# One mask of each layer border moved from VectorE to GpSimd, with an affine step placed behind it

**Profile.** How to read it: one execution, slowest core, us unless ns; L and a number is a source line. 1 busy time by engine, 2 the same in 40 slices (tenths; PEclk the granted TensorE clock), 3 DMA queues, 4 the chain that set the end, 5 groups by cost and what they waited for, 6 DMA issues and landing times. The chain is left out here.

```text
span 363.6 us, 5317 instructions; the slowest of 8 cores (358.5 to 363.6 us)
## 1 busy us (share of the span) xinstructions
PE 312.4 (86%) x1778; PEld 216.9 (60%) x1778; DVE 281.0 (77%) x766; ACT 219.5 (60%) x354; POOL 190.7 (52%) x295
## 2 busy tenths in 40 slices
PE   2439978899798779989979968899896999999995
PEld 0437857458367557846836846685582576354484
DVE  3999997677999989868797998885947947936521
ACT  2887477694582266689248225767925754845732
POOL 1416454398426658569842565767998644700000
PEclk9967999999999699999989969999999999999999
DMA  6999312300110000014111000300240000000101
GB/s 172 268 300 294 121 59 60 115 0 2 58 60 0 0 0 3 0 59 134 42 59 58 2 0 0 116 2 0 71 161 2 1 3 0 0 2 0 58 2 58
DMA packets 11436, 21.27 MB, mean 59 GB/s; under 512 B 1425, under 2 KB 8081, under 8 KB 11282
## 3 DMA queue, kind: packets, MB, share of 16 engines
q1 hardware_dynamic: 11120, 20.88, 18.3%
q10 hardware_dynamic: 290, 0.07, 0.1%
HBM read 19.89 MB, written 1.05 MB: 58 GB/s over the span
## 5 line engine op out<-in xcount | busy, mean ns | idle before, releaser
L1207 PE MATMUL agg<-X,prob 128*128 128x257 f32 x288 | 75.0, 415 | 5.4 <-ACT prob L943 5.2
L1207 PEld LDWEIGHTS agg<-X,prob 128*128 128x128 f32 x288 | 58.1, 208 | 17.3 <-ACT prob L943 8.7
L1271 PE MATMUL ff<-w2s,prob 128*128 128x256 f16 x576 | 65.0, 273 | 0.6 <-DVE prob L579 0.6
L336 POOL TENSOR_TENSOR prob<-prob,nbr_t 128x512 f32<-128x512 f32 x40 | 49.5, 1256 | 27.3 <-DVE prob L527 27.3
L1271 PEld LDWEIGHTS ff<-w2s,prob 128*128 128x128 f16 x576 | 56.0, 98 | 8.6 <-DVE prob L579 1.5
L1247 PE MATMUL work<-inT,w1s 128*128 128x512 f16 x192 | 47.6, 388 | 10.1 <-DVE prob L579 7.3
L895 ACT ACTIVATE h<-h,shift,rstd 128x256 f32<-128x256 f32 x48 | 27.9, 599 | 42.6 <-DVE shift L456 42.1
L943 ACT ACTIVATE prob<-prob,s 128x512 f32<-128x512 f32 x48 | 34.0, 718 | 27.1 <-POOL prob L336 25.0
L319 POOL TENSOR_TENSOR var_e<-mv,eps_row 128x1 f32<-128x1 f32 (+1 forms) x66 | 15.0, 227 | 60.0 <-DVE mv L564 21.5
L1247 PE MATMUL agg<-inT,w1s 128*128 128x512 f16 x192 | 44.3, 381 | 0.4 <-DVE prob L579 0.4
L320 POOL TENSOR_TENSOR rstd<-var_e,neg_half 128x1 f32<-128x1 f32 (+1 forms) x66 | 38.2, 579 | 5.2
(11 more groups left out here) (139 smaller groups left out, 566.1 us busy)
## 6 DMA issues: line engine op xcount, KB each, us to landing
chunk<-in_w SPq DMA_DIRECT2D x20, 512.0 KB, 4.5
prob<-in_adj SPq DMA_DIRECT2D x8, 512.0 KB, 13.8
row_s<-in_rows SPq DMA_DIRECT2D x1, 1536.0 KB, 26.8
h<-in_x SPq DMA_DIRECT2D x2, 512.0 KB, 6.1
nbr<-in_x SPq DMA_DIRECT2D x2, 512.0 KB, 4.1
attn_row<-in_attn_rows SPq DMA_DIRECT2D x1, 512.0 KB, 26.5
out<-nbr_t SPq DMA_DIRECT2D x2, 256.0 KB, 2.1
out<-nbr_t SPq DMA_DIRECT2D x4, 128.0 KB, 1.9
```

The costliest lines, as they stand in the source:

```text
L336: pool.tensor_tensor(prob[:, 1 - half, t], prob[:, 1 - half, t], nbr_t[:, t, half * U:(half + 1) * U], ALU.subtract)\
L1207: ins = pe.matmul(sum_bank[half][r][:, 0:D + 1], prob[:, 1 - half, t, r * P:(r + 1) * P], X[:, t, :], start=(t == 0 or bool(near) and t == ...
L1271: ins = pe.matmul(ff[r % 2][:, 0:D], hid[:, k, i, r * P:(r + 1) * P], w2s[:, slot, j, k], start=(k == 0 and i + j == 0), stop=(k == KH - 1 ...
```

**Timings so far.**

| what | value |
|---|---|
| median of 3 runs | 365.13 us (364.38 to 365.25) |
| profiled execution: time, span of the slowest core | 365.41 us, 363.6 us |
| spans of the eight cores | 358.5 to 363.6 us |
| TensorE matmul busy | 312.4 us (86%) |
| VectorE busy | 281.0 us (77%) |
| ScalarE busy | 219.5 us (60%) |
| GpSimd busy | 190.7 us (52%) |
| masks on GpSimd (L336) | 40, mean 1256 ns, 49.5 us; 27.3 us idle ahead of them, ended by VectorE's scores |
| scores on VectorE (L527) | 32 in the largest group, mean 740 ns |

**Task.**

```python
for l in range(attn_w.shape[0]):
    si = x @ attn_w[l, :d]
    sj = x @ attn_w[l, d:]
    scores = si[:, :, None] + sj[:, None, :] + attn_b[l]
    scores = jnp.where(scores >= 0, scores, 0.2 * scores)
    scores = jnp.where(mask, scores, -jnp.inf)
    attn = jax.nn.softmax(scores, axis=-1)
    agg = jnp.einsum('bij,bjd->bid', attn, x)
    h = layernorm(x + agg, g1[l], beta1[l])
    ff = jax.nn.gelu(h @ W1[l] + b1[l], approximate=False) @ W2[l] + b2[l]
    x = layernorm(h + ff, g2[l], beta2[l])
```

**Modification.** In the two units A behind a border, tile 4 is masked by GpSimd in its queue of masks and no longer by VectorE right behind the scores. The affine step of the last row tile (X tile 7) leaves its place ahead of that mask and goes behind it.

```diff
-        DVE_MASKS = [((0,) if l == 0 else (UR,), (2, 4, 7) if l == 0 else (3,))[half] for l in range(L) for half in range(HALVES)]
+        DVE_MASKS = [((0,) if l == 0 else (), (2, 4, 7) if l == 0 else (3,))[half] for l in range(L) for half in range(HALVES)]
...
                 for t in range(UR if l else 0, NT):
                     mask(A, t)
+                    if l and t == UR:
+                        affine(A - 1, UR - 1)
                     if l == 0 and t == 2:
                         own_edge(NT - 1)
...
                         for do, r in ((power, 0), (mask, 0), (power, 1), (affine, 0), (power, 2), (mask, 1), (power, 3), (mask, 2),
-                                      (affine, 1), (affine, 2), (mask, 3), (affine, 3)):
+                                      (affine, 1), (affine, 2), (mask, 3)):
```

**Effect.** Change in run time: -0.26%.

The change took 364.08 us against 365.19 us (medians of 20 runs each); the ratio is 0.9974, interval 0.9964 to 0.9985, or 0.95 us less (0.55 to 1.3). In a second series, beside the experiments and on one chip, it was 0.9995 (0.9983 to 1.0008). The two do not agree, which is taken up at the end.

The account below looks back on a forecast made before the run. VectorE's run-up to unit B was taken to bound the borders, with the gain capped by tile 5's sums on TensorE. Between 0.7 us gain (0.35 us a border) and nothing, it forecast 364.9 us, range 363.9 to 366.2 us.

Parts of the forecast that it names:

- the likeliest case: Whole kernel: between a gain of 0.7 us and nothing, 364.9 us; chance of staying within 0.3% was 0.72.
- the gain is capped on TensorE: Second border: tile 5's sums run until about 228.02 us ahead of the guard's spreading, so only 0.54 us idle is winnable.
- 0.35 us a border: Both borders: gain left from TensorE's 0.54 us idle time after GpSimd's later masks; 0.7 us in all.
- GpSimd's later masks: Masks of tiles 5 and 6 begin about 0.5 us later; tile 5's exponential and sums come 0.15 to 0.2 us later.
- what the mask cost: VectorE's run-up to unit B: removing the mask takes out 0.69 us at each border, at most 1.4 us.
- The collision that takes everything back: First row maximum reading two SBUF tiles meets GpSimd's affine step; one more 0.7 us delay takes back VectorE's gain.
- two full collisions: At the borders both maxima are held up, tile 5's sums slip 0.8 us, each border loses 0.3 to 0.6: 366.2 us.

**Why the prediction was right in the main, and where it was not.**

The time, 364.08 us against 365.19 (ratio 0.9974, interval 0.9964 to 0.9985), lies in the range of 363.9 to 366.2 us, and the forecast was a small gain at most. The measured gain of 0.95 us is larger than the 0.2 us of the likeliest case (364.9 us).

**The main cause.** With its mask gone, VectorE has the guard of unit B ready about 0.9 us earlier at each border (6.74 us after the first far score, the score of tile 4; before 7.62 and 7.73, medians of the cores). The first score of unit B comes 0.41 and 0.52 us earlier, together 0.93 us, alike on seven of the eight cores; on the eighth, from which the prediction was read, it is 0.23 and 0.35 us. That is the size of the gain of the first series; that the two agree so closely may be chance, as the last paragraph of this section shows.

**Right: the gain is capped on TensorE.** The prediction said that the sums of tile 5 stand ahead of the spreading of the guard, so that only the 0.54 us for which TensorE had been idle could be won there. After the change that idle time is gone. From the guard to the first score of unit B a core took 1.60 us before and 2.07 us with the change. With the spreading put ahead of those sums, and ScalarE's copy of the result ahead of a weight split, it took 1.59 us again, and unit B started another 0.48 us earlier at each border although VectorE and GpSimd did the same work: the cap is shown. The prediction did not have ScalarE's part in it. With the change the weight split ends at 227.04 us and the copy begins at 227.06, so the split held unit B back about as long as the sums did; no run moved one without the other.

**Right in number by luck: 0.35 us a border.** The prediction took 0.15 to 0.2 us for GpSimd's later masks from the 0.54 us of idle time. On the core that it had read the gain at that border is indeed 0.35 us (9.16 to 8.81 us), but two terms were wrong in opposite ways. The sums of tile 5 came 0.40 us later (5.24 to 5.64 us after the far score): the masks of tiles 5 and 6 began 0.79 us later and not 0.5 (2.89 to 3.68 us), mainly since the second affine instruction, which now met a row maximum, took 0.96 us where it had taken 0.64. And there was more than 0.54 us to win: the spreading begins at 226.42 us, 0.16 us ahead of the end that its row gives for the sums (226.58), so it came 0.30 us earlier; ScalarE's copy follows it 0.05 us closer.

**Wrong in size: what the mask cost.** It was priced at 0.69 us from the slowest core, where the far score came late, behind about 7 us of TensorE at the lower clock, and GpSimd was idle; there it cost 0.73 us. On the usual core the mask met the affine step on GpSimd, and VectorE lost 0.90 us to it. These 0.17 us more are all but 0.01 us of the difference between the 0.23 and 0.35 us of that core and the 0.41 and 0.52 us of the others.

**Wrong: the collision that takes everything back.** The likeliest case was put between 0.7 us and nothing, since the row maxima that read two SBUF tiles would meet GpSimd's work once more and lose 0.7 us. The first does meet it (0.68 us became 1.23), but the second, which met a mask before, now meets less of one (1.42 us became 0.90): the sum hardly moved, 2.10 and 2.13 us. This is the step that failed: a delay was added without following the one that was already there. It also set a delay on VectorE against the whole gain, though by its own cap VectorE had time to spare: the guard now waits 0.74 us to be spread and 0.21 us is the usual distance, so about 0.5 us of further delay would have cost nothing (an estimate). That two full collisions can take most of the gain was right: with the mask moved and the affine step left ahead of it, both maxima met a mask (1.47 and 1.42 us), the guard came at 7.51 us, and unit B started at 9.11 us, hardly earlier than before (9.22); the sums of tile 5 were nearly as late there, so that the run does not show the collisions alone. Where the far score came late, one collision was left and unit B started at 8.32 us. So the affine step's new place is worth 0.30 us on the usual core, and costs 0.49 us on one whose far score is late. At the end of the kernel the old place was no worse: 363.46 us, against 364.27 us for the change in the same series.

**Not foreseen: how little of it is sure at the end.** When the change was timed again on one chip the ratio was 0.9995 (0.9983 to 1.0008) with the same 8.81 us at every border, and the mean span of the cores fell by only 0.33 us. Without any mask of tile 4, and with the spreading first, 1.9 us of earlier start gave 1.2 to 1.3 us of mean span. Stretches at a lower TensorE clock between the borders, at them and after them differ from core to core and are worth as much as the gain. That they come more often because work begins earlier is not shown: the mean granted clock was lower with the change (0.9669 against 0.9698), but without the mask it was 0.9691. In the first series the change ran at a mean granted clock of 0.948 on cores 0 to 3 and 0.968 on cores 4 to 7, in the second at 0.967 on both; for the kernel before, the clocks of the first series are on record for one execution only (0.961 to 0.981). Whether the end gains nearer 0.2 or 0.95 us stays open.

**What to carry to other kernels.**

Before pricing an instruction at a stage border, read that border on several cores: here the slowest core's border began 1.2 to 1.3 us late, and GpSimd was idle there where on the others it was busy. When one engine is relieved, look for what its result waits for next, here a block of matmuls placed ahead of a small transpose, and on ScalarE a weight split placed ahead of a copy, since reordering these was worth as much again at the border as the relief itself (0.48 us against 0.41 and 0.52). When work moves between VectorE and GpSimd, follow every VectorE instruction with two SBUF inputs through the new order, the delays that go away as well as those that come, and ask whether the path has time to spare at that place.

**What the runs showed of the hardware.**

Two cores of one execution of the change took 127.04 and 129.63 us from unit A's sums at the second border to the end. Core 6 and then core 1, columns: window, its length, busy us (and count) of TensorE, its weight loads, VectorE, ScalarE and GpSimd, granted clock, DMA share, GB/s:

```profile
330.00:350.00 20.00, 20.00 (x129) 12.88 (x128) 7.65 (x11) 11.83 (x21) 0.00 (x0) 1.00 0.07 27
```

```profile
262.00:264.00 2.00, 2.00 (x18) 1.66 (x16) 0.00 (x0) 0.00 (x0) 1.92 (x3) 0.81 0.01 3
264.00:266.00 2.00, 2.00 (x17) 1.66 (x16) 0.00 (x0) 0.00 (x0) 1.84 (x5) 0.81 0.00 0
...
334.00:336.00 2.00, 2.00 (x9) 0.84 (x8) 1.81 (x3) 1.34 (x3) 0.00 (x0) 0.81 0.00 0
336.00:338.00 2.00, 2.00 (x9) 0.80 (x8) 1.34 (x3) 1.46 (x3) 0.00 (x0) 0.81 0.70 262
```

Core 1 was granted 0.81, between the levels of 1.2 and 2.4 GHz, in slice after slice while TensorE was busy without a break; core 6 had 1.00 from 330 to 350 us, and 0.81 only from about 262 to 267 us. Falls to 0.50 look different in the rows: in the kernel before, core 0 was at 0.50 for about 3 us (188 to 192 us), just after its TensorE had stood idle for 2 us, while core 1 had 1.00 after idling in the same way.

A fall to 0.50 across a border shows in the time: the 19 of 96 profiled borders at which it lasted about 7 us until after the guard of unit A are the 19 whose first far score came about 1.2 us late.

VectorE and GpSimd hold each other up in both directions: where the affine instruction met VectorE it took 0.96 us in place of 0.64, where a row maximum with two SBUF inputs met GpSimd it took up to 1.51 in place of 0.68.
